# Loading the point coordinates of a neighbour-search kernel: five transfers with strided rows in place of eight with contiguous rows

### Which function is being tuned?

```python
def _knn_indices(xyz, k):
    sq = jnp.sum(xyz * xyz, axis=1)
    d2 = sq[:, :, None] + sq[:, None, :] - 2.0 * jnp.einsum('bdn,bdm->bnm', xyz, xyz)
    _, idx = jax.lax.top_k(-d2, k)
    return idx

idx = _knn_indices(xyz, K)                       # K = 8
idx_t = jnp.transpose(idx, (0, 2, 1))[:, None, :, :]
for i in range(NUM_BLOCKS):                      # 4
    shortcut = points
    p = _lrelu(points)
    g = _group_point(p, idx_t)
    c = jnp.einsum('oi,bin->bon', w_center[i], p)
    gn = jnp.einsum('oi,bikn->bokn', w_neighbor[i], g)
    points = (c + gn.sum(axis=2)) / (K + 1.0) + shortcut
```

### What does the change do?

Chunk c of a batch now holds coordinates c, 4 + c, 8 + c, ..., so that partition p holds coordinates 4p to 4p + 3, which are neighbouring rows in memory. Batch 0 is loaded by three transfers (chunk 0, chunk 1, chunks 2 and 3 together), batch 1 by two (chunks 0 and 1, chunks 2 and 3). A transfer of two chunks reads 4 KB in one piece for each partition; a transfer of one chunk reads 2 KB out of every 8 KB. The heads wait for the transfer that their chunk is in.

```diff
-        xyz_loaded = [[sem(f"xyz_loaded{b}{c}") for c in range(CT)] for b in range(B)]
+
+        LOADS = [[slice(0, 1), slice(1, 2), slice(2, 4)], [slice(0, 2), slice(2, 4)]]
+        xyz_loaded = [[sem(f"xyz_loaded{b}{i}") for i in range(len(LOADS[b]))] for b in range(B)]
...
             for b in range(B):
-                for c in range(CT):
-                    sp.dma_start(xyz[:, b, c, :], ctx_dram[b, c * P:(c + 1) * P, :]).then_inc(xyz_loaded[b][c], 16)
+                ctx_b = ctx_dram[b].rearrange("(p c) n -> p c n", c=CT)
+                for chunks, loaded in zip(LOADS[b], xyz_loaded[b]):
+                    sp.dma_start(xyz[:, b, chunks, :], ctx_b[:, chunks, :]).then_inc(loaded, 16)
...
             def xyz_heads(b, tiles):
                 for c in tiles:
-                    se.wait_ge(xyz_loaded[b][c], 16)
+                    se.wait_ge(xyz_loaded[b][((0, 1, 2, 2), (0, 0, 1, 1))[b][c]], 16)
```

### What did one profiled run look like?

One profiled execution on the slowest core, in us unless ns is written; L12 is line 12 of the kernel. 1 busy time (PEld: TensorE's weight loads), 2 busy tenths in 40 slices (PEclk: granted clock), 3 DMA queues, 4 the chain that ended last, 5 costly groups with the idle time before them and its releaser, 6 DMA issues.

```text
span 77.6 us, 1198 instructions
## 1 busy us (share of the span) xinstructions
PE 74.1 (95%) x457; PEld 65.5 (84%) x457; DVE 59.7 (77%) x99; ACT 41.3 (53%) x75; POOL 18.4 (24%) x29
## 2 busy tenths in 40 slices
PE   3999999999999999999999999999999999999970
PEld 1399979997999977789998888999888899988870
DVE  1079994999999999999976799993799999274440
ACT  6399999998877996533626222282333335410000
POOL 6200036899999980000000000000000000000000
DMA  0999992003034530000000000000000000003334
GB/s 20 316 341 370 362 402 81 8 0 68 0 68 101 106 68 0 0 0 8 4 0 0 0 0 0 0 0 8 0 0 0 0 0 0 0 0 135 135 135 135
DMA packets 6213, 5.57 MB, mean 72 GB/s; under 512 B 3520, under 2 KB 4288, under 8 KB 6208
## 3 DMA queue, kind: packets, MB, share of 16 engines
q1 hardware_dynamic: 6208, 5.51, 22.2%
HBM read 3.67 MB, written 1.05 MB: 61 GB/s over the span
## 4 chain that ended last, share of the span: by engine, by line
PE 95%; DVE 1%; issue 0%
PE bank L465 30%; PE bank L491 19%; PE bank L496 19%; PE bank L426 18%; PE bank L511 4%; PE bank L448 2%; PE bank L442 2%; PE bank L456 1%; DVE feat L385 0%; DVE zeros L388 0%; PE bank L459 0%
## 5 line engine op out<-in xcount | busy, mean ns | idle before, releaser
L491 PE MATMUL bank<-mix,t_tail 128*128 128x512 f32 (+2 forms) x68 | 17.7, 383 | 0.0
L496 PE MATMUL bank<-mix,t_head 128*128 128x512 f32 (+2 forms) x68 | 17.6, 381 | 0.0
L277 ACT ACTIVATE act_head<-feat 128x512 fp32r<-128x512 f32 x12 | 7.6, 632 | 16.8 <-DVE feat L373 16.8
L465 PE MATMUL bank<-wt_tail,act_head 128*128 128x256 f32 x64 | 16.5, 285 | 0.0
L465 PE MATMUL bank<-wt_head,act_head 128*128 128x256 f32 x64 | 16.4, 283 | 0.0
L496 PEld LDWEIGHTS bank<-mix,t_head 128*128 128x128 f32 x68 | 12.4, 188 | 2.3
L491 PEld LDWEIGHTS bank<-mix,t_tail 128*128 128x128 f32 x68 | 12.2, 188 | 2.2 <-ACT mix L249 0.2
L366 DVE TENSOR_TENSOR t_tail<-bank,t_head 128x512 fp32r<-128x512 f32 x16 | 10.7, 687 | 4.2 <-ACT t_head L270 4.1
L270 ACT ACTIVATE t_head<-bank 128x512 fp32r<-128x512 f32 x16 | 9.4, 595 | 5.8 <-PE bank L465 5.0
L465 PEld LDWEIGHTS bank<-wt_tail,act_head 128*128 128x128 f32 x64 | 12.2, 191 | 0.2
L465 PEld LDWEIGHTS bank<-wt_head,act_head 128*128 128x128 f32 x64 | 12.2, 191 | 0.1
(11 more groups left out here) (46 smaller groups left out, 87.6 us busy)
## 6 DMA issues: line engine op xcount, KB each, us to landing
xyz<-ctx_dram SPq DMA_DIRECT2D x8, 256.0 KB, 3.9
feat<-x_dram SPq DMA_DIRECT2D x2, 512.0 KB, 7.0
out_dram<-feat SPq DMA_DIRECT2D x3, 256.0 KB, 2.0
wt<-wt_dram SPq DMA_DIRECT2D x1, 512.0 KB, 5.7
out_dram<-feat SPq DMA_DIRECT2D x1, 192.0 KB, 1.9
left_t<-left SPq DMA_TRANSPOSE x6, 2.5
out_dram<-feat SPq DMA_DIRECT2D x1, 64.0 KB, 1.6
```

The costliest lines, as they stand in the source:

```text
L277: se.activation(act_head[:, b, t, :], feat[:, b, t, :], ACT.Prelu, alpha=SLOPE).then_inc(act_head_ready[b], 1)
L465: mm = pe.matmul(t_ps[b][m % H][:, j * D:(j + 1) * D], left_part[:, b, t, m * P:(m + 1) * P], right_part[:, layer, t, :], start=(start and ...
L491: pe.matmul(ps[:, cols], t_tail[:, b, m, t * P:(t + 1) * P], mix[:, b, m, cols], start=(m == 0), stop=False)
L496: mm = pe.matmul(ps[:, cols], t_head[:, b, m, t * P:(t + 1) * P], mix[:, b, m, cols], start=False, stop=(m == NT - 1))
```

### What were the times without the change?

| | before |
|---|---|
| time, median of 3 runs | 79.99 us (79.65 to 80.27) |
| time of the profiled execution | 79.41 us |
| its span in the profile | 77.6 us |
| PE busy | 74.1 us (95%) |
| PEld busy | 65.5 us (84%) |
| DVE busy | 59.7 us (77%) |
| ACT busy | 41.3 us (53%) |
| POOL busy | 18.4 us (24%) |
| xyz transfers | 8 of 256 KB, 3.9 us median from issue to landing |
| granted TensorE clock | 1.00 (mean of the core) |

### What was expected?

The prediction took TensorE to bound the kernel; removed issues that no engine waits for and a slip that just fits the slack summed to 0, within 0.3 us either way, giving 80.0 us, range 79.3 to 80.8.

### What happened to the run time?

Run time went up by 1.3%.

The changed kernel takes 81.21 us, median of 4 runs (80.59 to 81.52); the kernel before takes 80.09 us beside it (80.2 was added to the three runs above). The ratio is 1.0133, with a 95% interval of 1.0075 to 1.0191: slower by 0.6 to 1.5 us.

The account below looks back on a forecast made before the run.

Parts of the forecast that it names:

- TensorE bounds the kernel: Whole kernel: TensorE work from 1.19 us to the last update at 75.28 us is the chain of waits.
- the first chunk lands as before: Batch 0, chunk 0: 256 KB issued first lands at about 3.27 us; up to 0.4 us later costs little.
- chunks 2 and 3 are both in at about 5.5 us: Batch 0: 512 KB more take 1.4 us at 375 GB/s; third head, squares and tails slip some 0.35 us.
- The slack of 0.3 to 0.6 us: Before batch 0's norms: sum of squares ends at 9.28 us, TensorE asks for it at 9.6 to 9.88 us.
- The strongest way to the slow side: Shared engines or slower strided rows: chunk 0 and batch 0's squares about 1 us later, two TensorE stalls, 81.0 us.

### Why was the prediction wrong?

It had forecast 80.0 us (79.3 to 80.8), no change; 81.21 us came. Point by point:

- **That TensorE bounds the kernel, and that only arrivals feeding its chain count: right.** In ten profiles, of eight kernels that differ in loads, waits and the order of work behind them, the span is the start of the norms product plus 67.9 or 68.0 us. From the kernel before to the changed one that start moved from 9.72 to 11.53 us, by 1.8 us, and the span by 1.9.
- **That the first chunk lands as before, at about 3.27 us: wrong.** The first chunk, 256 KB in pieces of 2 KB as before but one piece out of every 8 KB, let the first head start at 4.42 us, and at 4.05 to 4.21 us in three other kernels that read it so. In the seven profiles that read it as a block, or one piece out of every 4 KB, it started at 3.27 to 3.56 us. This lifts the earliest start of the norms product from 9.7 or 9.8 us to between 10.4 and 10.7 us. The prediction allowed for a landing up to 0.4 us late; it was 1.15 us late, and PE idled 0.75 us.
- **That chunks 2 and 3 are both in at about 5.5 us, so that the third head slips by 0.35 us and just fits the slack: the step that failed.** The joined transfer landed at 7.2 us, and the third head slipped by 2.1 us, from 5.12 to 7.22 us. The estimate took a mean rate (375 GB/s) for a landing time. A transfer is in only when the last of its sixteen increments is: here fourteen were in at 6.27 us and the last at 7.20 us. In five kernels with joined transfers, this one among them, it landed at 6.3 to 7.2 us whether rows were spread or the blocks solid (at 8.0 us in a sixth), and the same eight transfers of the kernel before landed chunk 3 at 5.7, 6.1, 7.1 and 7.3 us in four executions.
- **The slack of 0.3 to 0.6 us was read rightly, but it was too small for the landing.** In the two later profiles of the kernel before, the sum was ready 0.4 and 0.6 us ahead of the norms product too. But a wait that lets chunk 2 go only with chunk 3 puts 4.3 us of heads, squares and sums behind the landing, so it fits only if the landing comes by 9.8 - 4.3 = 5.5 us, and no execution showed one so early. The one profile behind the prediction, of 79.41 us where the median was 79.99, had the earliest of them all, 5.7 us.
- **The strongest way to the slow side was the case.** It named late landings of chunk 0 and of the squares, two stalls of TensorE and 81.0 us; slower by over 1% was given a chance of 0.16.

**The main cause** is the joined wait. The head of chunk 2 may start only when the transfer with chunk 3 is in, and the sum of squares, for which TensorE waits, is then 4.3 us behind a landing that comes at 6.3 to 7.3 us. With this wait alone added to the kernel before, its transfers untouched, the kernel took 80.76 us, ratio 1.0107 (1.0039 to 1.0175), and its profile shows the chain of the changed kernel. What the wait alone costs shows at one and the same landing: behind chunk 3 landed at 7.1 us with a wait to each chunk the sum was ready at 10.27 us, 3.15 us later, and behind a joined landing at 7.2 us it was ready at 11.4 us, 4.2 us later. The changed kernel has 1.0133. With 0.55 us of work taken from behind the landing, and all reads left as changed, it took 80.53 us, ratio 1.0081 (1.0047 to 1.0116); this interval and that of 1.0133 overlap, so the gain is likely rather than shown. Whether joining the transfers themselves adds to it is open: with solid joined transfers and the same wait the kernel took 81.35 us, 0.6 more than with the wait alone, and the intervals overlap.

**The spread reading** costs too, but nothing that shows in this kernel's time: with the same five transfers and nothing spread the ratio was 1.0172, no lower than 1.0133. It makes the first chunk 0.5 to 1.15 us late, but the stall that this makes lies in front of the later one and is swallowed by it: the two feed one start time by its maximum, and don't add. With eight spread transfers and no joined wait the kernel was slower still (81.59 us, ratio 1.0208, 1.0158 to 1.0257): there chunk 3 was in only at 8.6 us, at 224 GB/s from 1.8 to 7.2 us where the changed kernel has 265 and the kernel before 335. In all profiles of that stretch the order is the same: 224 GB/s spread in pieces of 2 KB (one profile), 265 to 275 with joined pieces of 4 KB (three), 283 to 335 unspread or spread over two (seven). So pieces of 4 KB help a spread read, as far as one profile against three shows; they don't make up for the spread.

The change saved three issues on SyncE's queue, and nobody was waiting for them.

The Trainium skill, page "DMA: Bandwidth & Descriptors", section "Rules for kernel authors", says to coalesce many small transfers into a large one, and that under 64 KB one pays mostly overhead. The transfers here had 256 KB before they were joined, and joining them did not pay: solid joined blocks of 512 KB took 81.35 us, ratio 1.0172 (1.0104 to 1.024), because what counts at this place is when the work that TensorE waits for may begin. The same page, section "Why a DMA increments its semaphore by 16 and not by 1", says that the engines of one transfer finish independently and that the full count comes with the last. The traces agree: the sixteen increments come one by one. In the late landings of batch 0 one to three of them came well behind the others: the last 1.0 us after the fifteenth with chunk 3 in at 7.1 us, 0.8 us with the changed kernel's 7.2 us, and 2.0 us after the thirteenth with the joined blocks' 8.0 us. The early landings had no such gap (0.35 us or less). The late first chunk of a spread read is of another kind: half of its increments were in by 2.9 to 3.4 us where rows weren't spread over four, and by 3.7 to 3.9 us where they were. Why an engine lags, and what makes a gap of 6 KB slow, stays open.

### What carries over to other kernels?

When transfers are joined, count the work that was done between their two landings: all of it now stands behind the later one, and here that was 4.3 us in place of 3.3. A slack that is smaller than the scatter of landings (5.7 to 7.3 us for one and the same transfer) is no slack, and one profile, above all one faster than the median, doesn't show the scatter. Bytes over a mean rate tell when most of a transfer is in; its consumer waits for the last of sixteen parts. To cost a change to loads, find the one consumer that the rest hangs on, and ask which of its inputs comes last.

### What did the runs show of the hardware?

- The same eight transfers, issued at the same times, brought chunk 3 in at 5.7, 6.1, 7.1 and 7.3 us in four executions (the last of them with one wait more in the kernel). In the two late ones thirteen of sixteen increments were in by 6.3 us.
- A transfer of 256 KB in pieces of 2 KB let its consumer start at 3.3 to 3.6 us when its pieces lay side by side or one in every 4 KB, and at 4.05 to 4.4 us when they lay one in every 8 KB. A gap of 2 KB cost nothing there (one profile), a gap of 6 KB 0.5 to 1.15 us (four profiles).
- TensorE starts at its lower clock level in every profile: the seven products of zeros with 512 columns come about 0.43 us apart, which is 1.2 columns a nanosecond. The pace rises with or during the first Gram products, and not always at the same time: in the changed kernel and two others the four first ones, of 384 columns, took 0.85 or 0.86 us from their start at 4.24 to 5.11 us, and 1.44 us where the pace was still low. In the first and second profile of the kernel before, products with 384 columns came 0.175 us apart from about 5.1 us on; in the third they came 0.32 us apart (1.2 columns a nanosecond, the lower level of 1.2 GHz) up to about 7.1 us, and 0.175 us apart only after that. The engine had done the same products of zeros before, and the granted clock of the stretch reads 1.00 in all three. The late rise put TensorE's own path 1.1 us back in that execution of 80.61 us (10.91 against 9.80 us, with the same start of the first head). About 0.5 us of that is its cost, an estimate, since the sum of squares would have held the norms product to about 10.4 us in any case. What caused it is open. Some of the scatter of the kernel before is thus not a matter of loads.
